# The second attention and the feed forward part in one block of engine programs

### What is the reference?

```python
x = _layernorm(x + attention_1(x, cond))       # 16 heads, int8-like rounding of q, k, v and p
x = _layernorm(x + attention_2(x, ctx))        # fp8-rounded inputs, 8 groups x 2 heads of 128, self and cross
x = _layernorm(x + ffn(x))

# ffn:
residual = hidden_states
x = _rmsnorm(hidden_states, ln1_w)
attn = _attention(x, Wq, Wk, Wv, Wo)           # causal, 16 heads of 32
mod = MOD_SCALE * jnp.tanh(attn @ A)
h = _rmsnorm(residual, ln2_w)
gate_pre = h @ W_in_base.T + mod * (h @ A) @ B
gate = jax.nn.silu(gate_pre)
up = h @ W_up_base.T
mlp_out = gate * up @ W_down.T
return residual + mlp_out
```

### Which lines change?

`build` opens one block and hands it to both functions. Both stages write their programs into it, so each engine goes from its last instruction of the attention to its first of the feed forward part by semaphores alone. Both stages' semaphores are gathered in one list and are cleared and freed behind the common block, followed by one meeting of all engines. No instruction of computation or transfer is changed.

```diff
--- before.py
+++ after.py
@@ -72,9 +72,10 @@
 class Mem:
 
 
-    def __init__(self, nc, ctx, stage):
-        self.nc, self.ctx, self.stage, self.sems = nc, ctx, stage, []
-        ctx.callback(self.release)
+    def __init__(self, nc, ctx, stage, sems=None):
+        self.nc, self.ctx, self.stage, self.sems = nc, ctx, stage, [] if sems is None else sems
+        if sems is None:
+            ctx.callback(self.release)
 
     def sb(self, name, shape, dt=F32):
         return self.ctx.enter_context(self.nc.sbuf_tensor(f"{self.stage}_{name}", shape, dt))
@@ -989,7 +990,7 @@
             normalise(1, 1)
 
 
-def second_attention(nc, A, W, M, ident, x1, x2, affine):
+def second_attention(nc, block, sems, A, W, M, ident, x1, x2, affine):
 
 
     QW, KV, J = HPG * HD2, HD2, SEQ // P
@@ -1002,7 +1003,7 @@
 
     HALVES, XRING = 2 * KINDS, 4
     with ExitStack() as ctx:
-        m = Mem(nc, ctx, "at")
+        m = Mem(nc, ctx, "at", sems)
 
         xq8 = m.sb("xq8", [P, KINDS, KB, SEQ], F32R)
         a_w, a_b = affine
@@ -1064,7 +1065,6 @@
         QUANTISED = {UNITS - 1: range(0, 4), UNITS: range(4, 8), UNITS + 1: range(8, 12), UNITS + 2: range(12, 14)}
         LAST_VISITS = range(14, VISITS)
         FILLERS = {UNITS: (0, 1, 2), UNITS + 1: (3, 4, 5, 6), UNITS + 2: (7, 8, 9)}
-        block = ctx.enter_context(nc.Block())
 
         def exists(d):
             return 0 <= d < UNITS
@@ -1728,7 +1728,7 @@
 MROWS = 96
 
 
-def feed_forward(nc, A, W, M, ident, folded, x1, x2, out, out_done):
+def feed_forward(nc, block, sems, A, W, M, ident, folded, x1, x2, out, out_done):
 
 
 
@@ -1740,7 +1740,7 @@
     EPAIRS, NPAIRS = EARLY // 2, NF // 2
     vm_w, a_w = folded
     with ExitStack() as ctx:
-        m = Mem(nc, ctx, "ff")
+        m = Mem(nc, ctx, "ff", sems)
         xn = M.xn
         ident_b, mask = m.sb("ident_b", [P, P], BF16), m.sb("mask", [P, P], BF16)
         xT = [m.sb(f"xT{i}", [P, KB, SEQ], F32R) for i in range(2)]
@@ -2325,8 +2324,12 @@
         W.allocate(m)
         ident = m.sb("ident", [P, P])
         first_attention(nc, A, x1, W, folded, ident, x2, M.xn, affine)
-        second_attention(nc, A, W, M, ident, x1, x2, affine)
-        feed_forward(nc, A, W, M, ident, folded, x1, x2, out, out_done)
+        sems = []
+        with nc.Block() as block:
+            second_attention(nc, block, sems, A, W, M, ident, x1, x2, affine)
+            feed_forward(nc, block, sems, A, W, M, ident, folded, x1, x2, out, out_done)
+        nc.clear_and_free_semaphores(sems)
+        nc.all_engine_barrier()
 
 
 def kernel(**inputs):
```

### What does the profiler show before the change?

The page is one execution under the profiler, slowest core; times in us unless marked ns, Lnnn a source line. Parts: engine busy times, 40 slices in busy tenths (PEclk is TensorE's granted clock), DMA queues, the critical chain, the costliest instruction groups (busy, mean ns, idle before and its releaser), DMA issues. The chain is left out here.

```text
span 461.9 us, 6993 instructions; the slowest of 8 cores (454.1 to 461.9 us)
## 1 busy us (share of the span) xinstructions
PE 373.9 (81%) x2214; PEld 304.2 (66%) x2216; DVE 363.1 (79%) x862; ACT 278.6 (60%) x640; POOL 172.3 (37%) x173
## 2 busy tenths in 40 slices
PE   5757589903856887999999899879388899999994
PEld 2346368802646765877777677657277798899983
DVE  0796988768978999988889889989766677565663
ACT  1326669566574767677768767977513585666610
POOL 1440860228484223535345324423262000006761
PEclk9988555765897999899999989999879899999998
DMA  8940520236254334144341417326472022075001
GB/s 199 302 161 15 172 94 1 70 112 160 77 175 138 125 104 137 56 136 118 103 135 49 138 46 157 118 91 184 137 179 84 1 92 92 1 217 154 0 1 45
DMA packets 22100, 50.53 MB, mean 109 GB/s; under 512 B 3664, under 2 KB 5248, under 8 KB 22016
## 3 DMA queue, kind: packets, MB, share of 16 engines
q1 hardware_dynamic: 22064, 50.08, 37.0%
HBM read 49.50 MB, written 0.52 MB: 108 GB/s over the span
## 5 line engine op out<-in xcount | busy, mean ns | idle before, releaser
L250 POOL TENSOR_TENSOR sh_w_kv<-sh_raw,sh_w_kv 128x512 fp32r<-128x512 f32 (+1 forms) x48 | 64.2, 1353 | 23.9 <-ACT sh_w_kv L228 23.4
L1102 PE MATMUL at_pq_ps<-sh_w_q,at_xq 128*128 128x512 f32 x128 | 37.4, 441 | 11.6 <-DVE at_xq L1491 7.3
L1306 ACT ACTIVATE at_e<-at_s_ps,at_nmax 128x256 f32<-128x256 f32 x64 | 29.7, 487 | 18.6 <-DVE at_nmax L1554 18.5
L1102 PEld LDWEIGHTS at_pq_ps<-sh_w_q,at_xq 128*128 128x128 f32 x128 | 25.8, 211 | 17.7 <-DVE at_xq L1491 7.7
L1417 POOL TENSOR_TENSOR at_q_rs<-at_q_ve,at_half 128x4 f32<-128x4 f32 x16 | 16.8, 1049 | 50.7 <-DVE at_q_ve L1507 50.7
L1175 PE MATMUL at_s_ps<-at_k_f,at_q_f 128*128 128x256 f32 x128 | 30.4, 380 | 1.6 <-ACT at_e L1306 1.4
L1175 PEld LDWEIGHTS at_s_ps<-at_k_f,at_q_f 128*128 128x128 f32 x128 | 24.1, 190 | 11.3 <-issue 8.5
L1852 POOL TENSOR_TENSOR ff_att<-sh_xn,ff_att 128x512 fp32r<-128x512 f32 x4 | 5.5, 1378 | 68.0 <-ACT ff_att L2129 68.0
L1203 PE MATMUL at_o_ps<-at_pT,at_v_f 128*128 128x512 f32 x64 | 30.1, 593 | 0.0
L250 DVE TENSOR_TENSOR sh_w_q<-sh_raw,sh_w_q 128x512 fp32r<-128x512 f32 x24 | 27.4, 1160 | 2.7 <-ACT sh_w_q L228 2.7
L1124 PE MATMUL at_pkv_ps<-sh_w_kv,at_xq 128*128 128x256 f32 x128 | 20.4, 321 | 11.0 <-DVE at_kn L1545 11.0
(11 more groups left out here) (311 smaller groups left out, 1119.2 us busy)
## 6 DMA issues: line engine op xcount, KB each, us to landing
sh_raw<-in_w_self SPq DMA_DIRECT2D x16, 512.0 KB, 7.0
sh_raw<-in_w_cross SPq DMA_DIRECT2D x16, 512.0 KB, 3.7
sh_raw<-in_wproj SPq DMA_DIRECT2D x16, 512.0 KB, 3.7
sh_raw<-in_w_gu SPq DMA_DIRECT2D x16, 512.0 KB, 4.3
sh_raw<-in_w_down SPq DMA_DIRECT2D x8, 512.0 KB, 5.5
sh_raw<-in_wqk SPq DMA_DIRECT2D x4, 512.0 KB, 3.6
sh_raw<-in_wkv SPq DMA_DIRECT2D x4, 256.0 KB, 6.7
sh_raw<-in_wq SPq DMA_DIRECT2D x4, 256.0 KB, 8.5
```

The costliest lines, as they stand in the source:

```text
L250: if scale is not None else ops.tensor_tensor(lo, src, f32(hi), ALU.subtract))
L1102: last = nc.tensor.matmul(pq_ps[j][:, :], xq8[:, 3 * kind, k, j * P:(j + 1) * P], w[:, d % 2, k, :], start=(k == 0 and y == 0), stop=(k == ...
L1306: last = nc.scalar.activation(e[u][:, i, :], s_ps[:, i, :], ACT.Exp, bias=nmax[u][:, i:i + 1], accum_out=den[u][:, i:i + 1])
```

### What were the times without the change?

| what | before |
|---|---|
| time, median of 3 runs | 464.84 us (463.18 to 465.47) |
| the profiled execution: span of its slowest core | 461.9 us |
| spans of the 8 cores | 454.1 to 461.9 us |
| PE busy, share of the span | 373.9 us, 81% |
| DVE busy | 363.1 us, 79% |
| ACT busy | 278.6 us, 60% |
| POOL busy | 172.3 us, 37% |
| HBM read | 49.50 MB |

### What was expected?

The bound at the handover was taken as one chain: DVE normalises, PE transposes, ACT and DVE split. Gains of 1.1 + 0.5 = 1.6 us off 464.8 gave 463.2 us, range 461.7 to 465.4.

### Faster or slower?

Slower: a run takes 0.56% more time than it did.

The kernel became slower: 466.09 us against 464.23 before (medians of 14 runs each), a ratio of 1.0056 with a 95% interval of 1.0039 to 1.0073, that is 2.6 us (1.8 to 3.4). The medians themselves lie 1.86 us apart, at the lower end of that interval. The ratios, and the means over several executions further on, leave disturbed executions out, while the medians hold all of them.

What follows compares the result with a forecast made beforehand.

Steps and rivals of the forecast that it cites:

- The meeting costs 1.1 us on the chain: Between DVE's last normalising and PE's first transpose: drain, meeting, clearing, meeting take 1.12 us; about 1.1 us come off.
- The memset would not hold the normalising beside it: GpSimd's 1.80 us memset, now starting beside DVE's last normalising, was expected not to delay it; no time added.
- the way to the other side: Memset makes DVE's last normalising wait until near 336.0; transposes start 0.7 us later, kernel about 465.6 us; no separate chance.
- slower by over 0.5%: Outcome class for the whole kernel, given 0.10, beside 0.68 for within 0.5% and 0.22 for faster by over 0.5%.
- GpSimd's work on B comes earlier, and so frees the split ahead of the maximum: With GpSimd 1.6 us and PE 1.1 us earlier, the split held by B's subtraction delays the maximum 0.5 us less.
- Nothing else leaves; the clearing of the semaphores moves behind the output: Attention keeps its order and semaphore clearing moves behind the output; no further gain or cost was counted.

### Why was the prediction wrong?

The main cause of the loss of 2.6 us (1.8 to 3.4): without the meeting of all engines between the two stages, GpSimd starts its next work at once, and that work runs into DVE's in two places. Its memset of 1.80 us held DVE's last normalising for 2.14 us instead of 0.49, and its cast and subtraction of the matrix B, which follow the memset, came 1.79 us earlier behind the start of the normalising and held DVE's weight splits, the operations that make the low parts of the weights, for up to 5.09 us instead of 0.74. With one wait more on GpSimd, which holds the memset until the rows are normalised, both holds go away, and the kernel is back at a ratio of 1.0003 (0.9983 to 1.0023) from 1.0056 (1.0039 to 1.0073).

Point by point:

- *The meeting costs 1.1 us on the chain.* Right in mechanism and size. With the memset held, the first transpose comes 0.54 us behind the start of the last normalising instead of 1.60: 1.06 us gained.
- *The memset would not hold the normalising beside it, since in the kernel before the memset at 335.27 did not visibly hold a neighbour.* This is the step that failed first. The neighbour was a weight split, an operation with two inputs in SBUF:

```profile
335.27 1.80 POOL L1831 MEMSET ff_kept<- 96x2048 f32 x1 [1.60 <-POOLq L93]
335.31 0.75 DVE L249 SCALAR_TENSOR_TENSOR sh_w_q<-sh_raw,sh_w_ln,sh_w_q 128x512 fp32r<-128x512 f32 x1 [1.11 <-PEq L93]
```

The normalising is another form, with one tensor input, and the memset beside it holds it: 2.14 us in the merged kernel, 2.00 in the kernel before with a memset added there, instead of 0.49. The prediction had named this as the way to the other side and priced it well, at 0.7 us later for the first transpose (it is 0.59) and 465.6 us for the kernel (464.8 and 0.7 add up to 465.5). Either lies above the upper end of its range, 465.4 us, so the range left out the case that came; that the kernel came out at 466.09 us, beyond the price too, is the next step. This case should have been the likeliest, where "slower by over 0.5%" was given 0.10. The Trainium skill, "SBUF — State Buffer", section "Who interferes with whom", states both halves: `tensor_scalar` can enter a mode that takes the pair of ports that VectorE shares with GpSimd, and where GpSimd's instruction was issued first it is then blocked for the whole of it, while an instruction with two SBUF inputs contends only with a GpSimd instruction that reads SBUF, not with one that only writes. The traces agree on both: 2.14 us for the one, behind a memset that started 0.09 us ahead of it, and 0.75 for the other.
- *GpSimd's work on B comes earlier, and so frees the split ahead of the maximum: 0.5 us gained.* Wrong in sign. The prediction looked at the one split that the subtraction holds before, and not at the six that stand ahead of it in DVE's queue (the low parts of the first three slots of the gate and up weights), behind which the inputs of the first scores wait. Before, the cast started 8.84 us behind the start of the normalising, when the six were through or, as on the slowest core, the sixth was running:

```profile
341.16 0.74 DVE L249 SCALAR_TENSOR_TENSOR sh_w_q<-sh_raw,sh_w_ln,sh_w_q 128x512 fp32r<-128x512 f32 x1
341.82 0.75 DVE L249 SCALAR_TENSOR_TENSOR sh_w_kv<-sh_raw,sh_w_ln,sh_w_kv 128x512 fp32r<-128x512 f32 x1
342.23 2.09 POOL L1844 CAST ff_b_w<-ff_kept 96x2048 fp32r<-96x2048 f32 x1 [3.69 <-DMA ff_kept<-in_b]
```

After, the cast came at 7.05 and the splits 0.6 us later than before, so two of them met the cast and the subtraction. That moved the first scores from 14.21 to 16.73 us. With the cast held behind the splits, the first maximum came 1.56 us sooner behind the first transpose: so much this collision costs at most (1.2 us on the cores whose clock was full at the scores), which is more than the whole forecast gain of the handover.
- *Nothing else leaves; the clearing of the semaphores moves behind the output.* The prediction put the end of the program at nothing. There the merged kernels lose 0.4 us in the spans and 0.3 us outside them. The tail, from the start of the last normalising of the output to the end of the span, is 4.25 us before and 4.69 after. It is 4.66 in the merged kernel with the memset held, 4.65 in the merged one with B's cast held behind the splits, and 4.25 in the unmerged one with the added memset. The time of an execution stands 2.1 us above its slowest span in all three merged kernels (means of 11 to 14 executions) and 1.8 us in the two unmerged ones. The output lands 2.0 us behind its issue both before and after. What is new behind it is the clearing of both stages' semaphores in one place; that this takes the 0.4 and the 0.3 us is argued from the diff and not shown.

The sum as the profiled executions have it, in means over the cores: 1.1 us gained at the meeting, 1.65 lost to the memset on the normalising (2.19 less 0.54), 1.7 lost behind it on DVE's splits (0.4 of it with a low clock of PE on four cores), 0.4 lost in the tail: 2.65 us slower. The runs measured 2.6 (1.8 to 3.4), in which the 0.3 us outside the spans are counted too.

Even without both collisions, the merge gained nothing that the time could show. With the memset held, 1.06 us are gained at the handover, and about 0.7 of them are paid back at the end of the program (0.41 in the tail, 0.33 outside the span). The mean span of the eight cores over all executions bears that out: 458.05 us against 458.76 before, 0.7 less (1.06 less 0.41 would be 0.65), while the time of the slowest core stays at a ratio of 1.0003 (0.9983 to 1.0023).

The profiled execution with the memset held shows less than that. Of the 0.95 us at the first maximum only 0.66 reached the last row. The 0.3 between lie in PE's clock. Several cores of every profile have a second stretch at the lower of its two levels (0.5 of full speed, 1.2 GHz) at some time between the first scores and the third maximum. One such window of the kernel with the memset held, on its core 7, and of the merged kernel, on its core 4 (busy us and counts of PE, PE's weight load, DVE, ACT and POOL, then granted clock as the mean of the window, DMA share and GB/s):

```profile
355.00:365.00 10.00, 8.13 (x56) 7.48 (x53) 5.73 (x15) 3.43 (x11) 0.00 (x0) 0.66 0.00 0
```

```profile
340.00:350.00 10.00, 8.38 (x67) 7.87 (x66) 10.00 (x7) 1.17 (x2) 7.11 (x2) 0.83 0.36 122
350.00:360.00 10.00, 10.00 (x105) 9.06 (x101) 4.27 (x8) 4.41 (x18) 0.00 (x0) 0.83 0.27 96
```

The distance from the second maximum to the third is 12.25 to 12.30 us on cores without such a stretch there, and 13.6 to 14.9 with one; four cores before and five with the memset held have one. That is a difference of 0.3 us in the means, from a single execution each. It is no lasting cost of the merge: over all executions the mean granted clock is 0.900 with the memset held and 0.898 before. In the merged kernel without that wait the stretch comes earlier. On the core shown, PE had been idle for 1.62 us until 349.66, and the clock is at its lower level from 351 to 353 us, in the first scores; that is the 0.4 us counted above. Only one of its eight cores has such a stretch between the second and the third maximum. What starts such a stretch stays open: PE waits for DVE ahead of the first scores on all eight cores of that kernel (1.1 to 2.5 us), and four of them were at full clock in their first scores. The merged kernel's first window (340 to 350 us) shows one more thing: DVE is busy for all of its 10.00 us with only 7 operations. That is how a hold looks in a busy count, as work.

### What carries over to other kernels?

A meeting of all engines also sets when an engine that is off the critical path starts its next work. Before one is taken away, list what each idle engine will start at once, and lay it beside what the busy engine runs at that time: here 1.1 us of meeting hid about 3 us of collisions between GpSimd and DVE. Look at the end of the program too: here 0.7 of the 1.1 us came back there. When evidence that two operations don't disturb each other is taken from a trace, it has to be the same form of operation, with as many inputs from SBUF and the same kind of partner. Work that an idle engine does ahead of need, such as a memset, is best tied to the step behind which it does no harm; here one wait of that kind took the whole loss back.

### What did the runs show of the hardware?

- A memset of GpSimd, 96x2048 in 1.80 us, holds a `tensor_scalar` of 128x512 from SBUF to SBUF that starts 0.08 to 0.09 us behind it until it is nearly through (0.49 becomes 2.00 to 2.14 us), and leaves a `scalar_tensor_tensor` with two SBUF inputs at 0.74 to 0.75.
- GpSimd's subtraction with two inputs holds such a `scalar_tensor_tensor` that starts 0.38 us behind it until it is over (5.09 us instead of 0.74 beside a subtraction of 4.93), though it works on 16 partitions only. It does not hold the `tensor_tensor` that reads one input from PSUM: 0.69 us at 344.43 in the kernel with the memset held, while the subtraction ran from 342.60 to 347.18.
- The hold works in the other direction too. GpSimd's cast of B takes 1.89 to 1.90 us where DVE's split of 0.75 is over or nearly over when it starts, 2.06 to 2.11 where it starts 0.4 us into one, and 2.39 to 2.45 where it starts 0.05 to 0.11 us into one.
- Closing a block and opening the next (drain, meeting, clearing, meeting) took 1.11 us between the last operation of DVE and its next, in both unmerged kernels (1.11 to 1.12 on their 16 cores).
